# Two query products made between the last value products of an attention stage

### What is the reference?

```python
hx = _layernorm(x, ln_g, ln_b)
q = (hx @ Wq).reshape(b, n, h, dh).transpose(0, 2, 1, 3)
k = (hx @ Wk).reshape(b, n, h, dh).transpose(0, 2, 1, 3)
v = (hx @ Wv).reshape(b, n, h, dh).transpose(0, 2, 1, 3)
q = _l2norm(q) * scale * qn_g
k = _l2norm(k) * scale * kn_g
...
attn = jax.nn.softmax(scores, axis=-1)
```

### Which lines change?

The query products of tiles 0 and 1 move from the query loop into the value pipeline: the first between the transposes of tile 8 and the value product of tile 7, the second between the transposes of tile 9 and the value product of tile 8 (counted from 0). The PSUM banks are dealt out in the new order. ScalarE's, VectorE's and GpSimd's instructions stay as they were, in the same order.

```diff
+        BEHIND = 2
+        EARLY_UNITS = {NT - 3: 0, NT - 2: 1}
+        for i in range(NT + BEHIND + 1):
             if i < NT:
                 plan_ring([("a3", i)])
...
+            v = i - BEHIND - 1
+            if v in EARLY_UNITS:
+                plan_ring([("pq", EARLY_UNITS[v])])
+            if v >= 0:
+                plan_ring([("pv", v)])
...
         for n in range(len(UNIT_TILES) + 2):
-            if n < len(UNIT_TILES):
+            if len(EARLY_UNITS) <= n < len(UNIT_TILES):
                 _, w, i = UNIT_TILES[n]
                 plan_ring([("p" + w, i)])
...
+            def unit_product(n):
+                s, w, i = UNIT_TILES[n]
+                product(("p" + w, i), opened(("p" + w, i))[0:TILE, :],
+                        [(of(hxT, al, kb, blk(i, TILE)), of((WA, WB)[s], al, kb, al)) for kb in range(FB)])
+
             @on_both_paths
             def _(fast_):
-                for i in range(NT + 3):
+                for i in range(NT + BEHIND + 1):
                     if i < NT:
                         counts_still(("a3", i), y3, i, fast_)
-                    if 2 <= i < NT + 2:
-                        ln_T(4, i - 2, xnB[i % 2])
-                    if i >= 3:
-
-                        v = i - 3
+                    if BEHIND <= i < NT + BEHIND:
+                        ln_T(4, i - BEHIND, xnB[(i - BEHIND) % 2])
+                    v = i - BEHIND - 1
+                    if v in EARLY_UNITS:
+                        if v == NT - 3:
+                            unit_split(pe, "aWq")
+                        unit_product(EARLY_UNITS[v])
+                    if v >= 0:
                         pe.wait_ge(hx_ready, v + 1)
                         product(("pv", v), opened(("pv", v))[0:TILE, :],
                                 [(of(hxT, al, kb, blk(v, TILE)), of(WB, al, kb, al)) for kb in range(FB)])
...
             for n in range(len(UNIT_TILES) + 2):
-                if n < len(UNIT_TILES):
-                    s, w, i = UNIT_TILES[n]
-                    if i == 0:
-                        unit_split(pe, ("aWq", "aWk")[s])
-                    product(("p" + w, i), opened(("p" + w, i))[0:TILE, :],
-                            [(of(hxT, al, kb, blk(i, TILE)), of((WA, WB)[s], al, kb, al)) for kb in range(FB)])
+                if len(EARLY_UNITS) <= n < len(UNIT_TILES):
+                    if UNIT_TILES[n][1:] == ("k", 0):
+                        unit_split(pe, "aWk")
+                    unit_product(n)
```

More of the change, by code:

```diff
@@ L511, in build @@
             plan_ring([("yy", hf, i) for i in range(NT)])
-        for i in range(NT + 3):
+        BEHIND = 2
+        EARLY_UNITS = {NT - 3: 0, NT - 2: 1}
+        for i in range(NT + BEHIND + 1):
             if i < NT:
                 plan_ring([("a3", i)])
-            if 2 <= i < NT + 2:
-                plan_ring([("xt", 4, i - 2)])
-            if i >= 3:
-                plan_ring([("pv", i - 3)])
+            if BEHIND <= i < NT + BEHIND:
+                plan_ring([("xt", 4, i - BEHIND)])
+            v = i - BEHIND - 1
[3 more added lines that the diff above has]
+                plan_ring([("pv", v)])
         HX = [(f, c) for f in range(FB) for c in range(3)]
```

### Where does the old version spend its time?

The page is one execution under the profiler, slowest core; times in us unless marked ns, Lnnn a source line. Parts: engine busy times, 40 slices in busy tenths (PEclk is TensorE's granted clock), DMA queues, the critical chain, the costliest instruction groups (busy, mean ns, idle before and its releaser), DMA issues.

```text
span 1644.1 us, 19789 instructions
## 1 busy us (share of the span) xinstructions
PE 1498.5 (91%) x7303; PEld 1192.6 (73%) x7303; DVE 886.4 (54%) x1640; ACT 539.3 (33%) x1102; POOL 297.9 (18%) x209
## 2 busy tenths in 40 slices
PE   6798989999999595999999979897999999999997
PEld 3586876778787474778887867665677777788885
DVE  3623355976434446865430566498566633366654
ACT  4322216651101124723132323366354452411110
POOL 0001010010200223450101410122211024034323
PEclk9899999999999697999999999997899999899999
DMA  6001363001031743111201022100000003011101
GB/s 179 31 0 58 95 206 119 26 28 38 27 122 47 242 129 116 61 39 53 86 1 52 26 86 59 39 1 1 1 1 27 1 1 115 0 39 51 38 26 62
DMA packets 53089, 95.77 MB, mean 58 GB/s; under 512 B 5445, under 2 KB 13689, under 8 KB 52864
## 3 DMA queue, kind: packets, MB, share of 16 engines
q1 hardware_dynamic: 49392, 87.42, 16.5%
q0 software_dynamic: 3600, 7.03, 1.6%
HBM read 68.32 MB, written 26.11 MB: 57 GB/s over the span
## 4 chain that ended last, share of the span: by engine, by line
PE 69%; DVE 15%; DMA 7%; ACT 4%; issue 4%; SPq 1%; POOL 0%; DVEq 0%; ACTq 0%; POOLq 0%
PE PS L2480 14%; PE PS L2481 14%; PE PS L2482 14%; PE PS L3106 5%; PE PS L2755 3%; PE PS L2756 3%; PE PS L2915 2%; PE PS L2923 2%; PE PS L2692 2%; PE PS L2769 2%; DVE chmax L2369 2%; PE PS L2770 2%; DMA x_mix<-xq 2%; PE PS L3085 2%; PE PS L3092 1%
## 5 line engine op out<-in xcount | busy, mean ns | idle before, releaser
L3106 PE MATMUL PS<-P,VX 125*128 125x250 f32 (+3 forms) x352 | 126.9, 443 | 0.0
L2369 DVE TENSOR_REDUCE chmax<-PS 125x1 f32<-125x500 f32 (+2 forms) x144 | 76.0, 547 | 59.8 <-PE PS L3039 29.9
L1619 ACT ACTIVATE P<-PS 125x250 f32<-125x250 f32 (+3 forms) x176 | 73.6, 431 | 98.2 <-PE PS L3095 58.3
L3039 PE MATMUL PS<-KA,QA 128*125 128x500 f32 (+2 forms) x144 | 76.7, 564 | 9.1 <-DVE chmax L2369 4.5
L2769 PE MATMUL PS<-y_hi,AT 125*125 125x512 f32 x200 | 80.8, 404 | 2.4 <-DVE y_lo L2297 2.4
L1400 ACT ACTIVATE hE_was<-PS,cols 128x500 f32<-128x500 f32 (+1 forms) x48 | 29.2, 609 | 161.0 <-PE PS L2482 160.9
L3085 PE MATMUL PS<-QA,KA 128*125 128x250 f32 (+1 forms) x176 | 78.0, 443 | 2.0 <-ACT P L1619 2.0
L2770 PE MATMUL PS<-y_lo,AT 125*125 125x512 f32 x200 | 79.7, 399 | 0.0
L953 POOL TENSOR_TENSOR WA_hi<-WA_was,zero 128x2048 fp32r<-128x2048 f32 x6 | 21.8, 3633 | 297.8 <-DMA WA_was<-in_L_gnn_W_dram 98.6
L2036 DVE SCALAR_TENSOR_TENSOR acc<-PS,gate,acc 125x512 f32<-125x512 f32 x70 | 52.6, 751 | 42.0 <-PE PS L2482 41.9
L2480 PE MATMUL PS<-yT_hi,mW_hi 128*128 128x500 f32 (+1 forms) x192 | 68.8, 358 | 0.0
(11 more groups left out here) (499 smaller groups left out, 4278.4 us busy)
## 6 DMA issues: line engine op xcount, KB each, us to landing
mW_was<-in_L_ffn_W_dram SPq DMA_DIRECT2D x16, 512.0 KB, 4.0
x_t<-in_x_dram SPq DMA_DIRECT2D x20, 250.0 KB
y_slots<-ysl SPq DMA_DIRECT2D x17, 256.0 KB, 2.0
W2all<-in_L_ffn_W_dram SPq DMA_DIRECT2D x8, 512.0 KB
W1all<-in_L_ffn_W_dram SPq DMA_DIRECT2D x8, 512.0 KB
x_mixed<-x_t SPq DMA_DIRECT2D x10, 250.0 KB
x_rows<-xnS SPq DMA_DIRECT2D x10, 250.0 KB
x_two<-X SPq DMA_DIRECT2D x10, 250.0 KB
```

Of the source, the lines that this page charges most:

```text
L1619: drain(act.activation(P[g % NP][:, off:w], bank(key)[0:TILE, off:w], ACT.Exp), key)
L2369: ins = dve.tensor_reduce(chmax[:, a, i, q:q + 1], bank(key)[0:TILE, 0:piece_width(i, q)], AX_X, ALU.max)
L3039: ins = pe.matmul(o[:, 0:even_w], QA[:, h, blk(i, TILE)], KA[:, h, 500 * q:500 * q + even_w], start=True, stop=not diagonal)
L3106: ins = pe.matmul(o[:, off:w], VX[:, b, j, DH * a:DH * a + 2 * DH], P[g % NP][:, off:w], start=(j == 0), stop=(j == last_key(c)))
```

### What were the times without the change?

| | before |
|---|---|
| median of 3 runs | 1646.29 us (1641.81 to 1649.76) |
| profiled execution | 1645.95 us, span 1644.1 us |
| TensorE (PE) busy | 1498.5 us, 91% |
| VectorE (DVE) busy | 886.4 us, 54% |
| ScalarE (ACT) busy | 539.3 us, 33% |
| GpSimd (POOL) busy | 297.9 us, 18% |
| chain that ended last | PE 69%, DVE 15%, DMA 7%, ACT 4%, issue 4% |

### What was predicted before the run?

VectorE was taken to bound the query stage from about 1066 us; ScalarE's first square 3.1 us earlier gives about 3 us, with tiles before GpSimd's split moving the gain between 3 and 7: 1642.8 us expected, range 1637.5 to 1648.0.

### Faster or slower?

About level: a run takes 0.26% less time than it did.

| | before | after |
|---|---|---|
| median, 21 runs each | 1646.29 us (1640.67 to 1649.76) | 1642.31 us (1636.85 to 1644.6) |
| profiled execution | 1645.95 us, span 1644.1 us | 1641.68 us, span 1639.9 us |
| ratio after to before | | 0.9974, 95% interval 0.9966 to 0.9982 |

What follows compares the result with a forecast made beforehand.

Steps and rivals of the forecast that it cites:

- The fill: TensorE's wait before value product 7: query product 0 takes 2.8 us of the 4.13 us, leaving 1.4 us of waiting.
- The clock: Value product 7, after so short a pause, runs at full clock instead of 0.56 and ends near 1047.4 us.
- the way to a slower kernel: Clock falls anyway at value product 7; value product 9 ends 2.3 us later: 1648.5 us; slower by over 0.5%: chance 0.05.
- What reaches the end: Query stage: ScalarE's first square starts 3.1 us earlier; VectorE, busy 9.56 of 10 us, lets about 3 us through.
- TensorE's 5.6 us: Query stage: the gain on TensorE, which the prediction said would not arrive in full, only about 3 us.
- The hold: Query stage: GpSimd's key-weight split holds VectorE's small scaling and keeps its place; one or two more tiles before it: gain 3 to 7 us.
- the two terms: Query stage: the first square 3.1 us earlier, and one or two more tiles before the split, moving the gain between 3 and 7 us.
- The second product: Query product 1, before value product 8: follows without a wait, 2.8 us; value product 9 still ends where it did, near 1056.0.

### Why was the prediction right?

**The main cause.** The first query product stands in a wait of TensorE, and so the query stage behind it begins and ends earlier. The wait ahead of value product 7 fell from 4.13 to 1.34 us, and the clock behind it, 0.56 over six microseconds before, was 1.00. With those two gains both query products were done by the time at which value product 9 ended before (ScalarE's copy of it started 17.26 us after the start of tile 8's normalization, against 17.14). The chains behind them began earlier, and the tenth unit vector, the normalized query tile with which the query stage ends, came 3.85 us earlier in the first pair of traces and 4.08 when the change was traced again, of a measured 4.3 us (3.0 to 5.6). The wait is not the whole of it: with one query product put behind the wait, where the 4.13 us and the low clock stayed, that tile still came 1.8 us earlier than before.

**The fill.** Said: one product is 2.8 us, 1.4 us of waiting remain. It measured 2.79 us off the wait and 1.34 left. Right.

**The clock.** Said: after so short a pause value product 7 runs at full clock; without that, value product 9 ends 2.3 us later. The granted clock was 1.00, and a kernel that moved nothing and only repeated an old product in the wait had value product 9 out 2.19 us earlier. Right, and the way to a slower kernel, in which the clock falls anyway, did not happen in any of the six traces with work in the wait. The Trainium skill, in "TensorE: Matmul & The Clock Gate", part 1, says that the default state of the clock is throttled and activity releases it. The traces agree in this much: behind a pause of 4.13 us the clock fell to 0.50, the 1.2 GHz level, and behind one of 1.34 us it stayed at 1.00. That a short pause always leaves the clock up is not shown: behind a pause of 2.0 us in the key stage, where the key products follow the query products, it fell in three of eight traces, with the change and without it, and these three took 1.2 us longer from the tenth query tile's unit vector to the first attention scores.

**What reaches the end.** Said: not TensorE's 5.6 us but about 3, since ScalarE's first square starts 3.1 us earlier and VectorE paces the stage. The square started 2.85 us earlier. The step was right in kind: with VectorE's small scaling of the sums taken out of both kernels, so that TensorE set the pace of the query stage (in its second half ScalarE's squares waited 1.1 to 1.2 us for it), the change brought 6.12 us to the tenth unit vector, and 1638.51 became 1633.20 us. With the scaling in, 3.85 us arrived.

**The hold.** Said: GpSimd's split of the key weights holds that scaling, it keeps its place, and one or two more tiles through before it put the gain between 3 and 7 us. One more tile, which is worth 3.28 us in this stage, got through, and the split ended 0.57 us earlier: 3.28 + 0.57 = 3.85 us. What was mis-sized is the weight of the two terms. The sum took the first square as what sets the stage and the hold as a spread around it; in eight traces the next unit vector started 1.81 or 1.82 us after the split ended, wherever the first square had stood. A kernel with one product put behind the wait started its first square only 0.89 us earlier and still gained 1.8 us on the stage, by one tile; a kernel whose clock alone was kept up started it 2.17 us earlier and gained 2.54 us, with no tile. That the predicted 3.5 us (1646.29 less 1642.8) came so near the 4.0 us between the medians is partly luck: with two tiles through it would have been 7.

**The second product.** The prediction built on both. With the first alone the tenth unit vector came 1.4 us earlier than with both (1.2 against the second trace of the change), and the times can't be told apart (ratio to before 0.9976 against 0.9980, intervals from 0.9957 to 0.9997 in all). The second fills no wait.

**What stays open.** The times resolve about 0.2% here, some 3 us; the products' order among themselves, the price of the clock, the product behind the wait and how much the hold cuts from the gain are known by single traces alone (in the times the change brought 5.3 us without the scaling, and 4.3 with it is within their spread). Why the clock falls behind the pause in the key stage in some executions and not in others is open. Attention, too, took 206.5 us in the first trace after, at a clock that rose earlier, against 209.5 before; the change traced again took 209.1, and a kernel without the change 206.6.

### What carries over to other kernels?

Work that is ready early is worth most in a wait: here the first product, in the wait, did all that both did, and the second added nothing that the traces show; a single product put behind the wait brought 1.8 us to the query stage in place of 3.85. A wait of TensorE costs its own length and the slow work behind it (4.13 us and 2.2 here). Then look at which engine paces the stage behind, since that decides how much of the gain arrives (3.9 of 6.1 us here, by the traces); a tiny instruction that another engine's long one holds can be that pace, and taking it out was worth 6.3 us (3.8 to 9.0 by the interval) of the kernel without the change (1638.51 against 1644.77), its own 0.17 us on each tile included. Count times from an instruction that the change can't reach, as two executions of the same code differ by more than the gain.

### What did the runs show of the hardware?

VectorE's scaling of 125x8 numbers, 0.17 us alone, took up to 3.04 us beside GpSimd's split, and ended within 0.04 us of its end. Beside GpSimd's memsets late in the query stage it took 0.81 and 0.47 us. Written in three operands with both inputs in SBUF it was held by the split the same way (2.87 us), but not by the memsets (0.17 us), while a sum over 125x512 (0.67 us) and a product with one input in PSUM (0.69 us) ran through the same split. The Trainium skill states this rule in "SBUF — State Buffer", section "Who interferes with whom": an instruction of VectorE in a two-port mode, or one with two SBUF inputs beside a GpSimd instruction that reads SBUF, contends for the shared port pair, and the one that comes second blocks until the first is done; a reduction does not contend. The traces agree for the three-operand form and for the sum; that the scaling in two operands runs in a two-port mode no trace shows, only that it was held, and each time the split had begun first.
